# Layernorm of the next tile moved ahead of the Wout matmuls, mask multiply moved from GpSimd to VectorE

**Profiler page.** The page is one execution under the profiler, slowest core; times in us unless marked ns, Lnnn a source line. Parts: engine busy times, 40 slices in busy tenths (PEclk is TensorE's granted clock), DMA queues, the critical chain, the costliest instruction groups (busy, mean ns, idle before and its releaser), DMA issues.

```text
span 4800.1 us, 73081 instructions; the slowest of 8 cores (4756.8 to 4800.1 us)
## 1 busy us (share of the span) xinstructions
PE 3180.6 (66%) x26658; PEld 2331.5 (49%) x26738; DVE 1592.8 (33%) x5335; ACT 978.5 (20%) x3010; POOL 424.9 (9%) x486
## 2 busy tenths in 40 slices
PE   2011857777685867767586776758677684867767
PEld 1011736455372645546273555537355472645546
DVE  2020333334333333333333333333333333333332
ACT  1020031130403022130402213040221303022130
POOL 1010010010101010010101001010100101001010
PEclk9555978888796988878697897877788676888878
DMA  9855816445271635527172543616255261635526
GB/s 129 133 150 144 254 54 201 142 155 183 75 241 59 202 114 167 176 90 240 40 229 88 185 158 124 210 47 217 88 176 167 93 207 61 205 121 167 176 67 224
DMA packets 382164, 715.24 MB, mean 149 GB/s; under 512 B 80970, under 2 KB 82028, under 8 KB 379252
## 3 DMA queue, kind: packets, MB, share of 16 engines
q1 hardware_dynamic: 347476, 570.52, 38.6%
q0 software_dynamic: 34336, 140.03, 10.7%
HBM read 657.52 MB, written 75.51 MB: 153 GB/s over the span
## 4 chain that ended last, share of the span: by engine, by line
PE 54%; DMA 15%; ACT 9%; DVE 8%; POOL 6%; issue 6%; SPq 1%; ACTq 0%; DVEq 0%; POOLq 0%
PE psA L748 33%; DMA slot<-WeT 7%; POOL EMq L609 6%; PE psA L688 5%; PE psA L474 5%; DMA AACC<-WeB 4%; ACT KVST L516 3%; ACT Xq L592 3%; DMA WeT<-AACC 3%; DVE ostage L818 2%; PE psA L806 2%; PE psA L620 2%; PE psA L443 2%; PE psA L584 2%; DVE Fv L797 1%
## 5 line engine op out<-in xcount | busy, mean ns | idle before, releaser
L748 PE MATMUL psA<-maskedA,slot 128*128 128x256 bf16 x8192 | 971.3, 282 | 96.6 <-DVE maskedA L728 64.1
L748 PE MATMUL psA<-maskedB,slot 128*128 128x256 bf16 x8192 | 942.7, 277 | 19.8 <-DMA slot<-WeT 18.7
L748 PEld LDWEIGHTS psA<-maskedA,slot 128*128 128x128 bf16 x8192 | 821.0, 101 | 238.9 <-issue 120.2
L748 PEld LDWEIGHTS psA<-maskedB,slot 128*128 128x128 bf16 x8192 | 806.9, 99 | 138.9 <-issue 35.2
L728 DVE TENSOR_TENSOR maskedA<-xnTb,MK 128x256 bf16<-128x256 bf16 x1024 | 226.2, 284 | 764.0 <-PE psA L748 761.9
L620 PE MATMUL psA<-V8a,EMq 128*128 128x65 bf16 x1024 | 97.1, 235 | 521.9 <-POOL EMq L609 521.9
L425 ACT ACTIVATE STT<-STT 128x1 f32<-128x1 f32 x64 | 13.0, 203 | 2021.0 <-DVE STT L422 2021.0
L688 PE MATMUL psA<-OST,WoutS 128*128 128x512 bf16 x992 | 251.7, 417 | 194.7 <-ACT AACC L692 164.8
L728 DVE TENSOR_TENSOR maskedB<-xnTb,MK 128x256 bf16<-128x256 bf16 x1024 | 223.5, 284 | 369.2 <-PE psA L748 369.0
L609 POOL TENSOR_TENSOR EMq<-Xq,mask 128x512 bf16<-128x512 bf16 x256 | 294.3, 1150 | 507.0 <-ACT Xq L592 506.8
L620 PEld LDWEIGHTS psA<-V8a,EMq 128*128 128x128 bf16 x1024 | 62.4, 117 | 549.8 <-issue 549.8
(11 more groups left out here) (95 smaller groups left out, 2912.4 us busy)
## 6 DMA issues: line engine op xcount, KB each, us to landing
slot<-WeT SPq DMA_DIRECT2D x512, 1024.0 KB, 6.6
xbuf<-x POOLq DMA_DIRECT2D x16, 2048.0 KB, 8.3
xr<-x POOLq DMA_DIRECT2D x32, 1024.0 KB, 8.5
out<-ostage POOLq DMA_DIRECT2D x64, 512.0 KB, 3.0
WeB<-ew POOLq DMA_DIRECT2D x8, 2048.0 KB, 20.3
WeT<-AACC SPq DMA_DIRECT2D x64, 256.0 KB, 2.3
qdup<-QEO POOLq DMA_DIRECT2D x16, 512.0 KB, 4.2
XTR<-qdup POOLq DMA_DIRECT2D x16, 512.0 KB, 4.6
```

What stands on the lines that cost most here:

```text
L748: last = t.matmul(moe_ps(psA, fc), slot[j % 3][:, k*1024+fc*128:k*1024+(fc+1)*128], mbuf[:, kc*256:(kc+1)*256], start=(e == 0 and kc == 0 ...
```

**Old kernel.**

| | before |
|---|---|
| median of 3 runs | 4786.42 us (4775.35 to 4802.53) |
| profiled execution: time, span | 4801.77 us, 4800.1 us |
| PE busy, DVE, ACT, POOL | 3180.6 us (66%), 1592.8 (33%), 978.5 (20%), 424.9 (9%) |
| mask multiply on POOL (L609) | 294.3 us in 256 instructions, mean 1150 ns |
| expert matmuls (L748) | 971.3 + 942.7 us |
| granted TensorE clock, slowest core | 0.794 of full speed |

**Reference program.**

```python
xn  = layernorm(x)                                   # x: [16, 4096, 1024] f32
q   = (xn @ Wq + bq)            -> 16 heads x 64
kv  = (xn @ Wdown + bdown) @ Wup + bup               # latent 256; split in k, v
# RoPE at the same position on q and k; attention over the 16 heads of one token
att = softmax(einsum('bthd,btgd->bthg', q, k) / 8)
a   = (att @ v) @ Wout + bout
chosen = argmax(xn @ gate_w.T)                       # one of 8 experts per token
moe = xn @ expert_w[chosen].T                        # expert_w: [8, 1024, 1024]
out = x + a + xn + moe
```

**Change tried.** The layernorm becomes a function, called for tile 0 ahead of the loop and for tile i+1 after the masks MK of tile i and before the Wout matmuls of tile i. The four parts of the expert stage follow one another without layernorm slices between them, and their masks for experts 0 and 1 of the first half are made ahead of the layernorm. xnloT has memory of its own; in exchange `ostage` goes, and the output tail adds into xr and stores from it. The load of the next x is issued before attention. The block-mask multiply EMq runs on VectorE instead of GpSimd.

```diff
     OST = E(nc.sbuf_tensor("OST", [128, 8 * 512], BF16, is_transpose_dest=True))
-    xnloT = OST
     AACC = E(nc.sbuf_tensor("AACC", [128, 8 * 512], BF16, is_transpose_dest=True))
-    ostage = E(nc.sbuf_tensor("ostage", [128, 2048], F32))
+    xnloT = E(nc.sbuf_tensor("xnloT", [128, 4096], BF16))
     Xq = [E(nc.sbuf_tensor(f"Xq{r}", [128, 512], BF16)) for r in range(2)]
     V8a = [E(nc.sbuf_tensor(f"V8a{r}", [128, 4 * 65], BF16)) for r in range(2)]
     AVS = [E(nc.sbuf_tensor(f"AVS{r}", [128, 4 * 64], BF16)) for r in range(3)]
...
-    Grow = ostage[0:8, 0:1024]
+    Grow = xr[0:8, 0:1024]
     Ghi = AACC[0:8, 0:1024]
     Glo = AACC[0:8, 1024:2048]
...
-    pend_p2 = []
-    for i in range(n_tiles):
-        par = i % 2
-        xnTc = xnTb[par]
-        xkey = f"xnT{par}"
+    def emit_ln(ti):
+        pl = ti % 2
...
         for s in range(4):
-            if pend_p2:
-                pend_p2.pop(0)()
             sr = s % 2
             xs = xbuf[:, s*1024:(s+1)*1024]
             st = STT[:, s*8:s*8+8]
             P.op("dve", (lambda v, xs=xs, st=st: v.reduce_sum(st[:, 0:1], xs, axis=AX.X)),
...
-                P.op("dve", c_lev, reads=[bk, xkey, "xnloTh0", "xnloTh1", "OST"],
-                     writes=["xnloTh0", "xnloTh1", "OST"], tag=f"t{i}lev{s}{half}")
-        while pend_p2:
-            pend_p2.pop(0)()
+                P.op("dve", c_lev, reads=[bk, xkl, "xnloTh0", "xnloTh1"],
+                     writes=["xnloTh0", "xnloTh1"], tag=f"t{ti}lev{s}{half}")
+
+    emit_ln(0)
+    for i in range(n_tiles):
+        par = i % 2
+        xnTc = xnTb[par]
+        xkey = f"xnT{par}"
...
+        if i + 1 < n_tiles:
+            P.dma("pool", "xin", mk_xin(i + 1), reads=["x"], writes=["x"], tag=f"xin{i+1}")
 
         def emit_head(q):
             r = q % 2
@@ -606,7 +608,7 @@
             P.op("dve", c_v8e, reads=["psBv0", f"V8a{r}"], writes=[f"V8a{r}"], tag=f"t{i}v8e{q}")
         def emit_em(q):
             r = q % 2
-            P.op("pool", (lambda g, r=r: g.tensor_tensor(
+            P.op("dve", (lambda v, r=r: v.tensor_tensor(
                     EMq[r][:, :], Xq[r][:, :], mask4[:, :], ALU.mult)),
...
+        for e in range(2):
+            pmbuf = (maskedA, maskedB)[e % 2]
+            pmkey = ("maskedA", "maskedB")[e % 2]
+            for hf in range(2):
+                def c_mskp(v, e=e, hf=hf, pmbuf=pmbuf, xnTc=xnTc):
+                    last = None
+                    for k in range(4):
+                        kc = hf*4 + k
+                        last = v.tensor_tensor(
+                            pmbuf[:, kc*256:(kc+1)*256],
+                            xnTc[:, kc*512:kc*512+256],
+                            MK[:, e*512:e*512+256], ALU.mult)
+                    return last
+                P.op("dve", c_mskp, reads=[xkey, "MK", f"{pmkey}h{hf}"],
+                     writes=[f"{pmkey}h{hf}"], tag=f"t{i}msk0_{e}_{hf}")
+        if i + 1 < n_tiles:
+            emit_ln(i + 1)
 
         for mc in range(8):
...
-
-        if i + 1 < n_tiles:
-            P.dma("pool", "xin", mk_xin(i + 1), reads=["x"], writes=["x"], tag=f"xin{i+1}")
 
...
                 for e in erange:
-                    if e < 8:
+                    skip_pre = (part == 0 and e < 2)
+                    if e < 8 and not skip_pre:
                         emit_prep(e, (0,))
                     if e >= 1:
                         emit_emm(e - 1, (0,))
-                    if e < 8:
+                    if e < 8 and not skip_pre:
                         emit_prep(e, (1,))
                     if e >= 1:
                         emit_emm(e - 1, (1,))
...
                             src = moe_ps(psA, fc).rearrange("p (h f) -> p h f", f=128)
-                            dst = ostage[:, :].rearrange("p (s f) -> p s f", f=1024)[:, :,
-                                                                                    fc*128:(fc+1)*128]
                             xsv = xr[:, :].rearrange("p (s f) -> p s f", f=1024)[:, 0:2,
                                                                                 fc*128:(fc+1)*128]
-                            return v.tensor_tensor(dst, src, xsv, ALU.add)
-                        P.op("dve", c_fin, reads=[f"moe{fc2}", "xrbuf", "ostg"],
-                             writes=["ostg"], tag=f"t{i}fin{tH}_{fc2}")
+                            return v.tensor_tensor(xsv, src, xsv, ALU.add)
+                        P.op("dve", c_fin, reads=[f"moe{fc2}", "xrbuf"],
+                             writes=["xrbuf"], tag=f"t{i}fin{tH}_{fc2}")
                 for h in range(2):
                     s = tH*2 + h
                     def c_st(g, sem, i=i, s=s, h=h):
                         g.dma_start(out_d[i*TT + s*128:i*TT + (s+1)*128, :],
-                                    ostage[:, h*1024:(h+1)*1024]).then_inc(sem, 16)
+                                    xr[:, h*1024:(h+1)*1024]).then_inc(sem, 16)
                         return 1
-                    P.dma("pool", "xout", c_st, reads=["ostg"], writes=["outd"], tag=f"t{i}st{s}")
+                    P.dma("pool", "xout", c_st, reads=["xrbuf"], writes=["outd"], tag=f"t{i}st{s}")
...
         for _pp in range(4):
-            pend_p2.append(lambda p=_pp, f=emit_p2_part: f(p))
-
-
-    while pend_p2:
-        pend_p2.pop(0)()
+            emit_p2_part(_pp)
```

More of the change, by code:

```diff
@@ L320, in c_srm @@
         return 21
-    P.dma("sp", "srm", c_srm, reads=["consts", "ostg"], writes=["Rm", "ostg", "BR"], ndma=21, tag="srm")
+    P.dma("sp", "srm", c_srm, reads=["consts", "ostg"], writes=["Rm", "ostg", "BR", "xrbuf"], ndma=21, tag="srm")
     def c_wres(g, sem):
@@ L345, in build_core @@
     P.op("dve", lambda v: v.tensor_tensor(Glo, Grow, Ghi, ALU.subtract),
-         reads=["ostg", "AACC"], writes=["AACC"], tag="glo")
+         reads=["ostg", "xrbuf", "AACC"], writes=["AACC"], tag="glo")
     def c_gt(t):
@@ L397, in build_core @@
     P.op("dve", c_mask4, reads=["b4"], writes=["mask4"], tag="mask4")
-    pend_p2 = []
-    for i in range(n_tiles):
-        par = i % 2
-        xnTc = xnTb[par]
-        xkey = f"xnT{par}"
+    def emit_ln(ti):
+        pl = ti % 2
+        xnTcl = xnTb[pl]
+        xkl = f"xnT{pl}"
         for s in range(4):
-            if pend_p2:
-                pend_p2.pop(0)()
             sr = s % 2
@@ L411, in build_core @@
             P.op("dve", (lambda v, xs=xs, st=st: v.reduce_sum(st[:, 0:1], xs, axis=AX.X)),
-                 reads=["x", f"st{s}"], writes=[f"st{s}"], tag=f"t{i}sum{s}")
+                 reads=["x", f"st{s}"], writes=[f"st{s}"], tag=f"t{ti}sum{s}")
             P.op("act", (lambda a, xs=xs, sr=sr: a.activation(SQ[sr][:, :], xs, AF.Square)),
-                 reads=["x", "SQk"], writes=["SQk"], tag=f"t{i}sq{s}")
+                 reads=["x", "SQk"], writes=["SQk"], tag=f"t{ti}sq{s}")
             P.op("dve", (lambda v, st=st, sr=sr: v.reduce_sum(st[:, 1:2], SQ[sr][:, :], axis=AX.X)),
-                 reads=["SQk", f"st{s}"], writes=[f"st{s}"], tag=f"t{i}sqs{s}")
+                 reads=["SQk", f"st{s}"], writes=[f"st{s}"], tag=f"t{ti}sqs{s}")
             P.op("dve", (lambda v, st=st: v.tensor_scalar(st[:, 2:3], st[:, 0:1], 1.0 / D, None, ALU.mult)),
-                 reads=[f"st{s}"], writes=[f"st{s}"], tag=f"t{i}mean{s}")
+                 reads=[f"st{s}"], writes=[f"st{s}"], tag=f"t{ti}mean{s}")
             P.op("dve", (lambda v, st=st: v.tensor_scalar(st[:, 5:6], st[:, 2:3], st[:, 2:3], EPS,
                                                           ALU.mult, ALU.subtract)),
-                 reads=[f"st{s}"], writes=[f"st{s}"], tag=f"t{i}msq{s}")
+                 reads=[f"st{s}"], writes=[f"st{s}"], tag=f"t{ti}msq{s}")
             P.op("dve", (lambda v, st=st: v.scalar_tensor_tensor(st[:, 6:7], st[:, 1:2], 1.0 / D,
                                                                  st[:, 5:6], ALU.mult, ALU.subtract)),
-                 reads=[f"st{s}"], writes=[f"st{s}"], tag=f"t{i}var{s}")
+                 reads=[f"st{s}"], writes=[f"st{s}"], tag=f"t{ti}var{s}")
             P.op("act", (lambda a, st=st: a.activation(st[:, 7:8], st[:, 6:7], AF.Ln)),
-                 reads=[f"st{s}", "consts"], writes=[f"st{s}"], tag=f"t{i}ln{s}")
+                 reads=[f"st{s}", "consts"], writes=[f"st{s}"], tag=f"t{ti}ln{s}")
             P.op("act", (lambda a, st=st: a.activation(st[:, 7:8], st[:, 7:8], AF.Exp, scale=-0.5)),
-                 reads=[f"st{s}", "consts"], writes=[f"st{s}"], tag=f"t{i}rstd{s}")
+                 reads=[f"st{s}", "consts"], writes=[f"st{s}"], tag=f"t{ti}rstd{s}")
             def c_norm(v, xs=xs, st=st, sr=sr):
@@ L431, in c_norm, with c_ab @@
                                        ALU.subtract, ALU.mult)
-            P.op("dve", c_norm, reads=["x", f"st{s}", "SQk"], writes=["SQk"], tag=f"t{i}norm{s}")
-            def c_ab(v, st=st, s=s, par=par):
+            P.op("dve", c_norm, reads=["x", f"st{s}", "SQk"], writes=["SQk"], tag=f"t{ti}norm{s}")
+            def c_ab(v, st=st, s=s, par=pl):
```

(12 more changed lines are left out.)

**After the run.** Change in run time: +3.1%.

The changed kernel takes 4935.46 us (median of 9 runs, 4918.56 to 5006.37), beside 4789.81 us for the kernel before (10 runs, 4771.49 to 4842.52). The ratio is 1.031, 95% interval 1.0287 to 1.0333: 3.1% slower. A slowdown was forecast, to 4900 us. The ratio leaves out executions such as that of 5006.37 us, in which the cores of one die had a lower granted clock than the others.

What follows compares the result with a forecast made beforehand. It took PE's wait for four serial layernorm slices ahead of Wout as the bound: 45 - 23 - 11.7 = +10.3 us for 14 tiles (+144). Less 23 in tile 0 and 11.7 in the last: +109, about 4900 us, range 4825 to 4975.

Steps and rivals of the forecast that it cites:

- Attention loop from 3.23 to 2.5 us, 11.7 us per tile: Attention's loop per quad of groups: mask multiply on DVE instead of POOL saves 0.73 us a loop, 11.7 us per tile.
- A loop of 1.8 us: Attention loop as short as DVE's own work: 23 us gained per tile, time near 4730 us; chance of faster 0.09.
- Wout starts 45 us later: Before Wout: four layernorm slices of 10 us in series; Wout starts at 1602.7 instead of 1557.7, 45 us lost per tile.
- Nothing left on PE to cover it: During the slices ahead of Wout, PE has no other work to cover the 45 us lost per tile.
- 23 us per tile back in the expert stage: Expert stage without slices: some 21 us of waits after the output tails and 2 us of transposes go.
- The exposed slices: Two slices after the output tails, not hidden behind matmuls: their waits go, some 21 us per tile.
- The 2 us for transposes: Layernorm transposes inside the expert stage leave it, 2 us gained per tile.
- Tile 0 gains too: In tile 0 Wout waits for weight staging until 456 us anyway, so only the 23 us gain stays.
- a cost of 10.3 us per tile: Net per tile for 14 tiles: 45 lost, 23 and 11.7 gained, +10.3 us each, +144 us together.

**Why the prediction was right.**

The forecast was 4900 us and a slowdown; the kernel takes 4935 us beside 4790. The main cause is the order. All four layernorm slices of the next tile now stand ahead of the Wout matmuls (the attention output times Wout) in TensorE's program. They form one serial chain of 10.0 us a slice, in which VectorE starts a slice as soon as it has finished the one before, and TensorE has nothing to do in it but their short transposes. Wout starts 47.3 us after the matmul from which the expert masks are made (10.3 us of masks, 37.0 us of slices) instead of 2.4 us. Against it stand the waits after the two output tails that go (20.2 us) and the faster attention (13.8 us, 13.0 of them from the first multiply on). A steady tile went from 276.5 to 289.2 us.

The parts were measured apart. With the new order and the multiply still on GpSimd the kernel took 5145.95 us, 356 us more than before. With the multiply on VectorE and the slices back between the expert parts it took 4581.44 us, 208 us less than before. 356 - 208 = +148 us; measured together: +146 us. The new buffers and the earlier load of x are in both of these kernels.

- **Attention loop from 3.23 to 2.5 us, 11.7 us per tile.** Right, and somewhat low: the first loops repeat after 2.3 us, later ones after 2.39 us, and attention with the projections ahead of it got 13.8 us shorter. VectorE's multiply takes 0.42 us where GpSimd's mean was 1.15 us. The Trainium skill, page "Trainium Architecture — The Big Picture", section "The five engines, in one table", calls GpSimd twice as slow as VectorE for streaming elementwise work; this trace shows 2.7 times for a 128x512 bf16 product.
- **A loop of 1.8 us, as long as VectorE's own work in it, was the forecast's way to a faster kernel.** It did not come. VectorE's 0.18 + 0.86 + 0.28 + 0.42 us per loop are not the whole cycle, since the reciprocal waits 0.63 us for the AV matmuls. And from the sixth loop on ScalarE runs without a gap: exp 0.60 us and eight copies of the attention output (OST) of 0.21 us, with their spacing 2.39 us. The timeline of ACT in the changed kernel shows one round:

```profile
1547.54 0.60 ACT L594 ACTIVATE Xq<-psA 128x512 bf16<-128x512 f32 x1
1548.17 0.21 ACT L655 COPY OST<-psB 64x64 bf16<-64x64 bf16 x1
...
1549.70 0.21 ACT L658 COPY OST<-psB 64x64 bf16<-64x64 bf16 x1
1549.93 0.60 ACT L594 ACTIVATE Xq<-psA 128x512 bf16<-128x512 f32 x1
```

- **Wout starts 45 us later, as four slices run in series through one buffer and in-order VectorE.** Right: 44.9 us in the tile compared, with slices of 10.0 us as forecast. That VectorE's order alone would hold the chain at 10.0 us is not shown; no run gives the slices a second buffer.
- **"Nothing left on PE to cover it".** Right about this kernel, and a matter of order alone. With two Wout blocks emitted inside each slice the kernel took 4708.67 us, 1.7% faster than before, with a layernorm chain of 36.3 us beside 37.0.
- **23 us per tile back in the expert stage.** This term was too large by about 4 us. The exposed slices gave 20.2 us, as forecast (21). The 2 us for transposes taken out from between the expert matmuls did not come: the two halves went from 59.0 + 61.3 to 59.3 + 62.1 us, so 19.1 us are left. TensorE's waits for weight slots rose from 31.8 to 85.9 us in all, 3.4 us per tile. With the slices back between the expert parts they were 34.5 us, and with loads of half the bytes the halves took 55.9 + 59.3 us. So the transposes had stood in time in which TensorE would otherwise wait for the loads.
- **Tile 0 gains too.** Roughly right: tile 1's idx matmul (the one from which its masks are made) comes 30.4 us earlier (726.4 to 696.0), where 23 for tile 0 and 11.7 for attention in tile 1 were forecast. What follows the last idx matmul got 4.3 us shorter (170.0 to 165.7), for which the forecast had no term.

The forecast was a cost of 10.3 us per tile and +109 us in all; the tile compared shows +12.7 us, and the medians differ by 146 us. It was low because the term of 23 us was 4 us too large; that the term for attention was 2 us too small made up for half of it. Core 0's span in the two traces grew by only 118 us (4800.1 to 4917.8), which looks closer to the forecast than it is. Two of its tiles before took 294.6 and 296.3 us, with a granted clock of 0.81 in their expert stages, where its other twelve took 276.1 us on average. With 276.1 us in their place the difference would be 156 us, by an estimate from these numbers.

**What to carry to other kernels.**

A stage moved ahead to take its waits out of one place must have other work behind it in the program of the engine that waits; here four slices that had been half hidden became fully exposed, and the two waits removed gave back less than half of what the new one cost (20.2 against 44.9 us per tile). When work is put into such a gap, look at every engine's order and not at TensorE's alone: the same eight Wout blocks took 9.9 us off a tile where their evictions stood between one slice and the next slice's square, and 16.6 us where each pair stood inside a slice, behind its square and ahead of its transposes. Look at the first tile as well, as it can wait for something else: a layernorm that stood behind tile 0's Wout came 28.5 us later, since Wout there waits for the expert weights to be prepared. And a change made of several parts should be timed in parts: the order alone cost 356 us here, and all the rest together, which is the multiply's move in the main, gave 208 us back.

**What the runs showed of the hardware.**

In some dense stretches the granted clock was neither the full one nor half. In the kernel with the slices back in the expert stage it stood at 0.81 on core 4, and 256 expert matmuls took 33.77 us (0.132 us each), where core 0 of the changed kernel had 17.63 us for 160 (0.110 us each) at a granted clock of 1.00. One of the eight windows of 8 us read on core 4, with the busy time of each engine, then granted clock, DMA share and GB/s:

```profile
2875.00:2883.00 8.00, 8.00 (x63) 6.63 (x61) 1.68 (x8) 0.00 (x0) 0.00 (x0) 0.81 0.76 234
```

In the kernel before the same clock stood in the expert stages of two of core 0's tiles, which took 294.6 and 296.3 us instead of 276.1. One such stretch, first on core 0, then on core 2 of the same die:

```profile
3240.00:3288.00 48.00, 48.00 (x367) 39.94 (x366) 15.23 (x52) 2.53 (x5) 0.00 (x0) 0.81 0.84 257
...
3240.00:3288.00 48.00, 46.28 (x419) 40.51 (x417) 16.38 (x56) 2.53 (x5) 0.00 (x0) 1.00 0.86 274
```

Core 1 had 0.81 together with core 0, from 3240 to 3272; core 2 had 1.00.

The Trainium skill, page "TensorE: Matmul & The Clock Gate", section "Seeing it yourself", describes a third state of 13/16 of the full clock (0.8125), which takes a whole die once three of its cores run dense matmuls. The level agrees with the 0.81 here. The rest does not, if the cores' times are laid side by side as the traces give them: in the rows above one core of a die has 0.81 and another 1.00. In the kernel with the slices back, cores 0 to 3 were all busy with matmuls for 22.6 to 23.6 of the 24 us from 2867 to 2891, and each had 1.00. What brings the 0.81 no run here shows.
